# Attention with values three steps behind the scores, folds in the values' bank, a two-pass ternary rounding, and six row tiles

### What is the reference?

```python
# per layer, x: [16, 2048, 1024]
x = x + attn(layernorm(x))        # 16 heads of 64, LoRA on q and v, softmax, projection
x = x + ffn(layernorm(x))         # bitlinear gate, up, down; silu(gate) * up
def _weight_quant(w):
    scale = 1.0 / jnp.clip(jnp.mean(jnp.abs(w)), 1e-05)
    return jnp.clip(jnp.round(w * scale), -1.0, 1.0) / scale
def _act_quant(x):
    scale = 127.0 / jnp.clip(jnp.max(jnp.abs(x), axis=-1, keepdims=True), 1e-05)
    return jnp.clip(jnp.round(x * scale), -128.0, 127.0) / scale
```

### What does the change do?

Values: in each window the value products run up to three steps behind the scores, step group 1 has none of them, and the eviction of the last window's values is no longer waited for right behind its scores. VectorE evicts the denominator's half before the values. Folds go to bank 6 ahead of the window's first value product (one round a window). A ternary tile is made in two passes: scale, min with 1 and conversion to int16; then max with -1 into bf16; its store converts bf16 to fp8. Sums run three a window for 16 windows, ternary tiles up to three a window from window 16. Six row tiles in place of four; 8 half-tile projections in place of 12 between attention and the first gate/up group, and 16 in place of 12 behind it.

```diff
-NWS, NWQ = 4, 3
-TERN_W0, NA = 14, 35
+NWS, NWQ = 4, 2
+TERN_W0, NA = 16, 35
-NPA, NPJ = 8, 20
+NPA, NPJ = 8, 16
...
-    xr = [sb("xr0", [128, 2, C], F32, J1), sb("xr1", [128, 2, C], F32, Cb + 24576)]
+    xr = [sb("xr0", [128, 2, C], F32, J1), sb("xr1", [128, 4, C], F32, Cb + 16384)]
...
-    wtmp = sb("wtmp", [128, 2048], BF16, J2)
-    wtq = [sb(f"wtq{i}", [128, 2048], F8, o) for i, o in enumerate((J2 + 4096, J2 + 6144, HK + 8192))]
+    wti = [sb(f"wti{i}", [128, 2048], I16, J2 + 4096 * i) for i in range(NWQ)]
+    wtq = [sb(f"wtq{i}", [128, 2048], BF16, J2 + 4096 * i) for i in range(NWQ)]
...
-                mark(e.tensor_tensor(dst, PS[:, 7, :], wfs[buf][:, hs_], ALU.add), "fold", kind, j, rnd)
+                mark(e.tensor_tensor(dst, PS[:, 6, :], wfs[buf][:, hs_], ALU.add), "fold", kind, j, rnd)
...
-                mark(e.tensor_scalar(x, x, cl(c_wr + t), MAGIC, ALU.mult, ALU.add), "wtn", i, 0)
+                if i >= NWQ:
+                    e.wait_ge(*at(f"tq{i % NWQ}", i - NWQ))
+                mark(e.tensor_scalar(q, x, cl(c_wr + i // 16), 1.0, ALU.mult, ALU.min), "wtn", i, 0)
                 e.wait_ge(*at("wtn", i, 0))
-                mark(e.tensor_scalar(wtmp[:], x, MAGIC, 1.0, ALU.subtract, ALU.min), "wtn", i, 1)
+                mark(e.tensor_scalar(wtq[i % NWQ][:], q, -1.0, None, ALU.max), "wtn", i)
...
                 if w > 0:
+                    den_hi(w - 1)
                     values(w - 1)
-                    den_hi(w - 1)
...
                     norm_rec(w - 1)
-                    fold_at(w, 1)
+                    if s == 0 and w in FOLD:
+                        fold_round(*FOLD[w])
...
-                weights(w, 0)
-                fold_at(w, 2)
                 if j + 1 < NP:
                     qk_evict(j + 1, 2 * qw, 7)
                 pj_at(w, 2)
+                weights(w, 0)
                 for kt in (3, 5, 7):
                     ln2_at(w, kt)
+                den_lo(w)
                 weights(w, 1)
-                den_lo(w)
-                weights(w, 2)
...
                 if kt == 0 and w >= 1:
-                    e.wait_ge(*at("pvc", s, w - 1))
+                    if s == 0 and w in FOLD:
+                        e.wait_ge(*at("fold", *FOLD[w]))
+                    elif s == 0 and w == TERN_W0:
+                        e.wait_ge(*at("wmean", "m"))
+                    else:
+                        e.wait_ge(*at("pvc", s, w - 1))
...
-                if n >= 2:
-                    pv(n - 2)
-                    pv(n - 1)
-                bank7(*divmod(x, KT // 2))
+                if c == 0:
+                    if w > 0:
+                        pv(n - 3)
+                        pv(n - 2)
+                        ones(w - 1, range(12, 15))
+                        pv(n - 1)
+                        ones(w - 1, range(15, 16))
+                elif c == 1:
+                    qk_a(w, 1)
+                    extra(w, 1)
+                    bank6(w)
+                elif c == 2:
+                    qk_a(w, 2)
+                    pv(n - 4)
+                    pv(n - 3)
+                    pv(n - 2)
+                    extra(w, 2)
+                else:
+                    pv(n - 3)
+                    pv(n - 2)
...
```

More of the change, by code:

```diff
@@ L9 @@
 F8 = mybir.dt.float8e4
+I16 = mybir.dt.int16
 AF = mybir.ActivationFunctionType
@@ L48 @@
 NU = 48
-NWS, NWQ = 4, 3
-TERN_W0, NA = 14, 35
+NWS, NWQ = 4, 2
+TERN_W0, NA = 16, 35
 def sums(w):
-    n = lambda v: min(NU, v * 7 // 2 + v % 2)
-    return range(n(w), n(w + 1)) if w < TERN_W0 else range(0)
+    return range(3 * w, 3 * w + 3) if w < TERN_W0 else range(0)
 def terns(w):
-    n = lambda v: 2 * v + (v + 2) // 3
-    return range(n(w - TERN_W0), min(NA, n(w - TERN_W0 + 1))) if w >= TERN_W0 else range(0)
+    n = lambda v: min(NA, (v * NA + 12) // 13)
+    return range(n(w - TERN_W0), n(w - TERN_W0 + 1)) if w >= TERN_W0 else range(0)
 assert [i for w in range(32) for i in sums(w)] == list(range(NU)) == list(range(48))
 assert [i for w in range(29) for i in terns(w)] == list(range(NA))
+assert max(len(terns(w)) for w in range(32)) == 3
 HOST_AT = (1, 5, 7, 11, 13, 17, 19, 23, 25, 27, 29)
@@ L90 @@
 FOLD_ORDER = (("q", 2), ("p", 0), ("q", 3), ("p", 1), ("q", 4), ("p", 2), ("q", 5),
-              ("q", 6), ("p", 3), ("q", 7), ("p", 4), ("p", 5), ("p", 6), ("p", 7))
+              ("p", 3), ("q", 6), ("q", 7), ("p", 4), ("p", 5), ("p", 6), ("p", 7))
 FOLD = {}
 for _r in range(28):
-    _w = (_r + 1, 1) if _r < 13 else (_r + 2, 1) if _r < 27 else (28, 2)
-    FOLD[_w] = (*FOLD_ORDER[_r // 2], _r % 2)
-FOLD_IN = {v[:2]: w for (w, c), v in FOLD.items() if v[2] == 0}
+    FOLD[_r + 1 if _r + 1 < TERN_W0 else _r + 2] = (*FOLD_ORDER[_r // 2], _r % 2)
+FOLD_IN = {v[:2]: w for w, v in FOLD.items() if v[2] == 0}
 WF_PREV = {("q", 2): ("q", 0), ("q", 3): ("q", 2), ("q", 4): ("q", 3), ("q", 5): ("q", 4), ("q", 6): ("q", 5),
@@ L223, in build_once @@
     names = """cst_in bvb_in bp_in xs0 xs1 xs2 xs3 xs4 wf_q wf_p wf_r wt0 wt1 wp0 wp1 sq0 sq1 sp_st wv0 wv1 wk0 wk1 wq0 wq1
-        wst0 wst1 wst2 wst3 tq0 tq1 tq2 wsh0 wsh1 th0 th1 wha wp_in xr0 xr1 xr2 xr3 x2s0 x2s1 x2s2 x2s3 gs0 gs1 us0 us1
+        wst0 wst1 wst2 wst3 tq0 tq1 wsh0 wsh1 th0 th1 wha wp_in xr0 xr1 xr2 xr3 xr4 xr5 x2s0 x2s1 x2s2 x2s3 x2s4 x2s5 gs0 gs1 us0 us1
         ds0 ds1 ds2 ds3 rl_in0 rl_in1 xd0 xd1 y0 y1
@@ L249, in xr_tile @@
     def xr_tile(ti):
-        return xr[ti % 4 // 2][:, ti % 2, :]
+        x = ti % 6
+        return xr[0][:, x, :] if x < 2 else xr[1][:, x - 2, :]
     def units(w):
@@ L300, in sp @@
             e.wait_ge(*at("qkm", s, NP - 1, 7))
-            for ti in range(4):
+            for ti in range(6):
                 x_rows(e, s, ti)
             for k in range(GT):
-                x_rows(e, s, GT + k)
+                x_rows(e, s, 6 + k)
                 reload(e, s, 0, k)
@@ L310, in sp @@
                 h_load(e, 1)
-            for ti in range(2 * GT, KT - 2):
+            for ti in range(6 + GT, KT - 2):
                 x_rows(e, s, ti)
@@ L354, in w_load @@
         elif i >= NWS:
-            e.wait_ge(*(at("wred", i - NWS) if i - NWS < NU else at("wtn", i - NWS - NU, 1)))
+            e.wait_ge(*(at("wred", i - NWS) if i - NWS < NU else at("wtn", i - NWS - NU, 0)))
         landed(e.dma_start(out=wst[:, i % NWS, :], in_=WF[i % NU]), f"wst{i % NWS}", i)
@@ L395, in x_rows @@
     def x_rows(e, s, ti):
-        if ti >= 4:
-            e.wait_ge(*at(f"x2s{ti % 4}", s, ti - 4))
+        if ti >= 6:
+            e.wait_ge(*at(f"x2s{ti % 6}", s, ti - 6))
         elif s == 0 and ti == 2:
-            e.wait_ge(*at("wtn", NA - 1, 1))
+            e.wait_ge(*at("wtn", NA - 1, 0))
         landed(e.dma_start(out=xr_tile(ti), in_=X[s * N + ti * 128:s * N + (ti + 1) * 128, :]),
-               f"xr{ti % 4}", s, ti)
+               f"xr{ti % 6}", s, ti)
     def gate_up(e, s, g, fw):
@@ L417, in reload @@
         ti = g * GT + k
-        e.wait_ge(*at(f"x2s{ti % 4}", s, ti))
+        e.wait_ge(*at(f"x2s{ti % 6}", s, ti))
         if g == 0:
@@ L480, in pool @@
                                 landed(e.dma_start(out=wp[:, j, :], in_=WN["p"][j]), f"wp{j % 2}", j)
-                if s == 0 and (w, 1) in FOLD and FOLD[w, 1][0] == "q" and FOLD[w, 1][2] == 1:
-                    q_store(e, FOLD[w, 1][1])
-                if s == 0 and w == 28:
+                if s == 0 and w in FOLD and FOLD[w][0] == "q" and FOLD[w][2] == 1:
+                    q_store(e, FOLD[w][1])
+                if s == 0 and w == 29:
                     e.wait_ge(*at("fold", "p", NP - 1, 1))
@@ L542, in bias_add @@
             e.wait_ge(*at("bp_in", 0))
-        e.wait_ge(*at(f"xr{ti % 4}", s, ti))
+        e.wait_ge(*at(f"xr{ti % 6}", s, ti))
         mark(e.tensor_tensor(xr_tile(ti), xr_tile(ti), bpb[:], ALU.add), "bpa", s, ti)
@@ L550, in x2_store @@
         landed(e.dma_start(out=x2_tile(s, ti), in_=xr_tile(ti).rearrange("p (h f) -> p h f", h=2)),
-               f"x2s{ti % 4}", s, ti)
+               f"x2s{ti % 6}", s, ti)
     def act(e):
@@ L769, in norm_rec, with norm_spread @@
                 mark(e.reciprocal(x, x), "rec", s, w)
+            def norm_spread(w):
                 e.wait_ge(*at("rec", s, w))
                 mark(e.transpose(dsb[:, 1, :].rearrange("p (a b) -> p a b", b=32),
-                                 x.unsqueeze(2).broadcast_to([128, 16, 32])), "spr", s, w)
+                                 dsb[:, 0, 0:512:32].unsqueeze(2).broadcast_to([128, 16, 32])), "spr", s, w)
             def norm_out(w):
@@ L785, in wsum, with wtern @@
                                      apply_absolute_value=True), "wred", i)
[L787 to L796, removed]
+            def wtern(i):
+                q, x = wti[i % NWQ][:], wst[:, (NU + i) % NWS, :]
                 e.wait_ge(*at(f"wst{(NU + i) % NWS}", NU + i))
@@ L810, in wmean @@
                 e.wait_ge(*at("lodp", "wsum"))
```

(103 more changed lines are left out.)

### Where does the old version spend its time?

How to read it: one execution, slowest core, us unless ns; L and a number is a source line. 1 busy time by engine, 2 the same in 40 slices (tenths; PEclk the granted TensorE clock), 3 DMA queues, 4 the chain that set the end, 5 groups by cost and what they waited for, 6 DMA issues and landing times.

```text
span 2873.0 us, 48890 instructions; the slowest of 8 cores (2864.9 to 2873.0 us)
## 1 busy us (share of the span) xinstructions
PE 2719.9 (95%) x16917; PEld 1176.9 (41%) x16917; DVE 1575.8 (55%) x2623; ACT 1531.0 (53%) x1793; POOL 171.4 (6%) x178
## 2 busy tenths in 40 slices
PE   5999988988899999999999999999879999999998
PEld 2433333333344444444444333333334444444443
DVE  5677767775687727446453333333456572763541
ACT  2488888886354415223322999999833241431330
POOL 0000011102202000000000000000120100000000
PEclk9999999999999999999999999999989999999999
DMA  7477755555665332342561000000353333232323
GB/s 192 136 251 242 235 175 193 186 180 165 184 203 159 118 110 96 122 113 74 165 180 38 9 9 9 9 9 1 109 142 102 111 102 133 89 107 96 99 94 112
DMA packets 97673, 349.00 MB, mean 121 GB/s; under 512 B 10144, under 2 KB 14240, under 8 KB 82848
## 3 DMA queue, kind: packets, MB, share of 16 engines
q1 hardware_dynamic: 74944, 282.44, 31.0%
q0 software_dynamic: 22496, 63.45, 8.2%
HBM read 308.10 MB, written 50.33 MB: 125 GB/s over the span
## 4 chain that ended last, share of the span: by engine, by line
PE 78%; DVE 10%; issue 5%; DMA 4%; ACT 2%; DVEq 0%; POOL 0%; ACTq 0%; POOLq 0%; SPq 0%
PE ps_all L1293 28%; PE ps_all L1423 15%; PE ps_all L1181 8%; PE ps_all L1172 7%; PE ps_all L1198 7%; PE ps_all L1082 5%; PE ps_all L1095 3%; PE ps_all L1360 2%; PE ps_all L1397 2%; DVE wst L800 1%; DMA rl<-s_x 1%; DVE qk L692 1%; ACT exps L562 1%; PE ps_all L1102 1%; DMA wv<-w_v 1%
## 5 line engine op out<-in xcount | busy, mean ns | idle before, releaser
L562 ACT ACTIVATE exps<-ps_all 128x1024 bf16<-128x1024 f32 x1024 | 988.9, 1022 | 209.0 <-PE ps_all L1198 195.6
L1293 PE MATMUL ps_all<-gus,xi_fm 128*128 128x512 fp8e4 x4096 | 921.2, 380 | 28.8 <-DVE hbuf L902 28.8
L1293 PEld LDWEIGHTS ps_all<-gus,xi_fm 128*128 128x128 bf16 x4096 | 392.2, 98 | 471.7 <-issue 37.4
L582 ACT ACTIVATE silu<-ps_all,col 128x512 f32<-128x512 f32 x256 | 176.0, 688 | 760.0 <-PE ps_all L1293 759.7
L1423 PE MATMUL ps_all<-ds,hi_fm 128*128 128x512 fp8e4 x2048 | 450.8, 379 | 3.8 <-DVE hi_fm L1057 2.3
L1172 PE MATMUL ps_all<-exps,v_tm 128*64 128x512 bf16 x2048 | 328.8, 394 | 22.2 <-ACT exps L562 13.5
L1198 PE MATMUL ps_all<-qk 64*128 64x512 bf16 x2048 | 313.2, 383 | 5.6 <-ACT exps L562 3.5
L1423 PEld LDWEIGHTS ps_all<-ds,hi_fm 128*128 128x128 bf16 x2048 | 197.9, 98 | 234.3 <-issue 5.6
L1181 PE MATMUL ps_all<-exps,oneb 128*64 128x512 bf16 x2048 | 266.8, 380 | 25.2 <-DVE qk L692 22.9
L660 ACT ACTIVATE hqt<-hbuf,col 128x512 f32<-128x512 bf16 x256 | 202.5, 803 | 68.2 <-DVE hq L1045 68.2
L902 DVE SCALAR_TENSOR_TENSOR hbuf<-ps_all,col,silu 128x512 bf16<-128x512 f32 x256 | 191.4, 748 | 86.5 <-ACT silu L582 85.0
(11 more groups left out here) (105 smaller groups left out, 1875.8 us busy)
## 6 DMA issues: line engine op xcount, KB each, us to landing
wst<-w_ffn SPq DMA_DIRECT2D x83, 1024.0 KB, 6.2
gus<-s_g SPq DMA_DIRECT2D x64, 512.0 KB, 4.4
gus<-s_u SPq DMA_DIRECT2D x64, 512.0 KB, 5.3
ds<-s_d SPq DMA_DIRECT2D x128, 256.0 KB, 3.1
xs<-x SPq DMA_DIRECT2D x32, 512.0 KB, 5.8
xr<-x SPq DMA_DIRECT2D x32, 512.0 KB, 5.3
s_x<-xr POOLq DMA_DIRECT2D x32, 512.0 KB, 5.7
rl<-s_x SPq DMA_DIRECT2D x32, 512.0 KB, 5.8
```

What stands on the lines that cost most here:

```text
L562: mark(e.activation(ex_tile(n), PS[:, 2 * (n % 3):2 * (n % 3) + 2, :], AF.Exp, scale=ASCALE), "ex", s, n)
L582: mark(e.activation(silu[:, n % 2, :], PS[:, 2 * (n % 2), :], AF.Silu, scale=cl(c_gs + (g % 2) * GT + k)), "si", s, g, n)
L1293: m = e.matmul(PS[:, 2 * (n % 2) + u, :], xi_fm[:, g % 2, cc, k * 128:(k + 1) * 128], gus[:, fw % 2, u, cc * 512:(cc + 1) * 512], start=cc ...
```

### What were the times without the change?

| what | value |
|---|---|
| median of three runs | 2877.72 us |
| profiled execution | 2874.55 us |
| its span on the slowest core | 2873.0 us |
| TensorE matmul busy | 2719.9 us (95%) |
| VectorE busy | 1575.8 us (55%) |
| ScalarE busy | 1531.0 us (53%) |
| TensorE share of the chain that ended last | 78% |
| TensorE busy from 700 to 800 us, where attention gives way to the FFN | 82.58 of 100 us, clock 0.93 |
| TensorE busy in the same place of the second sequence, 2100 to 2200 us | 86.68 of 100 us, clock 0.95 |

### Faster or slower?

The kernel now needs 0.7% less time.

The changed kernel takes 2858.33 us (median) against 2880.54 us for the kernel before, measured beside it: ratio 0.993, 95% interval 0.9905 to 0.9955, so about 20 us faster. Some launches of either kernel run in a slower state, at a lower granted clock, and the ratio leaves these out. The profiled execution took 2854.97 us, its slowest core 2853.4 us.

A forecast was written before the change was run, and what follows sets the result against it. In attention TensorE and ScalarE were taken to limit in turns, VectorE deciding how well they mesh. Terms of -22 (evictions, folds), -4 (lagging values) and -10 us (FFN) gave 2878 - 36 = 2842 us, range 2818 to 2868.

The forecast's parts named there:

- 22 us of waits: First sequence's attention: evictions ahead of weight passes, folds off bank 7 and one pass fewer remove 22 of 29 us.
- values lagging three steps should save some 2 us a sequence: Attention, both sequences: fewer waits for exp and value evictions, some 2 us a sequence, -4 us in all.
- The warning on the other side: Ternary tiles: VectorE waits for slow converting stores with two buffers; 35 waits of 1.5 us give about 2894 us.
- The move to the FFN: Change to FFN: six row tiles unchain loads from stores, cutting TensorE's wait for gated products; 5 us a sequence, -10 us.
- The faster last pass: Ternary tiles on VectorE: last pass may get shorter, both its sides being two bytes wide; no size given.

### Why was the prediction right in its range and too large in its gain?

I forecast 2842 us, 36 us faster, with a range of 2818 to 2868. Measured were 2858.3 us and a ratio of 0.993, 20 us faster: inside the range, a little over half of the gain.

**The main cause of the gain: weight passes no longer hold up VectorE's evictions in the first attention stage, which fell from 596.9 to 568.5 us.** TensorE waited 21.0 us there for q/k evictions, which stood in VectorE's order behind passes of 1.22 us over weight tiles; after it waits next to nothing for them. Either half of the change does this. With the two-pass rounding alone the stage took 571.3 us, with the new order and the three old passes 568.3 us. With both, and stores that hold nothing up, it took 559.4 us. The windows with sums were helped by the order alone: 17.6 to 17.0 us, and still 17.6 us with the two-pass rounding alone. The order is several edits in one (lag, evictions ahead of passes, folds in the other bank), which no run took apart.

I had put 22 us of waits plus 2 us for the values against that stage; it gave 28.4. That these lie so close is luck, because two things that I had not in the sum offset each other. The change made a new wait in this stage too, for the copy of the denominator's second half: 21.0 us on the median core where there was almost none. So TensorE's idle time fell only from 51.8 to 37.6 us, half of what the stage gave. The other half does not show as idle time in the profile: a matmul's record lasts 0.38 us while eight in a row take 1.05, so records overlap, and a start that is late by less than this overlap leaves no gap. In twelve windows with sums and the same products, idle time fell by 1.4 us and the time by 6.2 us. Waits read off the rows before were thus a lower bound of what they cost.

**The step that failed: "values lagging three steps should save some 2 us a sequence".** In the second sequence, which of these changes only the order touches, the attention stage grew from 534.5 to 543.2 us. The waits that I counted did shrink: for exps from 8.4 to 7.3 us and for value evictions from 1.3 to nothing, on the median core. But I did not look at what the lag takes out of the gap between the denominator's last product and the next q/k product in the same bank. Two value steps, about 0.5 us together, used to cover, with two score steps, VectorE's 0.72 us copy; with them gone TensorE stands 0.51 us at the turn of each of 28 windows, 14.0 us in all. Moving the last products with ones ahead of two value products, with no work changed, took the stage to 531.8 us and the kernel to 2834.4 us. The turn thus cost 11.4 us.

A second cost that I had not in the sum are the waits that the change gave each product with ones. With the second sequence put back to the old order but with these waits kept, the stage took 541.9 us, 7.4 more than before; the projections' place adds under 1 us there, in the last windows. In the new order, taking fifteen of sixteen of the waits out gave 3.7 us back. So the new order without its turn wait is worth 2.7 us as it stands (531.8 against 534.5), and without the extra waits an estimated 6 to 10 us: 6.4 if they cost 3.7 us (528.1 against 534.5), 10.1 if they cost what they did in the old order (531.8 against 541.9, both with them). No run had both mended.

**The warning on the other side came true in part.** I wrote that VectorE might wait for the converting stores with two buffers for three, at 52 us if every tile waited. (My 2894 us for that case is 52 us on top of 2842; had the 52 us replaced the 22 gained, as I put it, it would have been 2916 us.) Eight of 35 tiles waited, 21.8 us, on the slowest core, and six to eleven tiles, 11.9 to 21.9 us, on the others. With three buffers and a store that converts nothing the first stage was 9.1 us shorter. With the two passes in the old spacing, three tiles over 10.4 us where the change has them over 8.2 us, almost no tile waited, so two buffers and the conversion were not enough for it; the bunching of tiles is part of the cause. The times at which the stores landed say that a third buffer alone would have ended the waits, but no run had it.

These waits also part the cores. TensorE stands for up to 3.97 us and finds its clock at half afterwards, between 380 and 660 us for 17.1 us in all on the slowest core and on one not at all. The length of the single stall seems to count more than the sum: another core had 21.9 us of store waits as well, but TensorE stood over 1.5 us only once, and its stage was 9.6 us shorter than the slowest core's. The metric takes the slowest core, which lost 5.1 us more against the median core than before.

**The move to the FFN: 10 us forecast, 6.2 measured** (644.5 to 642.6 us and 770.8 to 766.5 us). TensorE's wait for gated products there fell from 13.3 to 9.4 us in the first sequence and from 10.8 to 6.2 us in the second, on the median core, so the mechanism was seen, and each sequence got less than the 5 us that I gave it. No run took the row tiles apart from the projections, so their shares stay open.

In sum: 24 forecast against 28.4 in the first attention stage, 2 against -8.7 in the second, 10 against 6.2 at the FFN, and 1.0 us from the stretches ahead of and between the stages. From these 26.9 us go 2.3 because medians of stages do not add up to those of cores, and 5.1 for cores drifting apart, which I had not in the sum: about 19.6 us on the slowest core.

**The faster last pass was a right guess.** I said that it may get shorter with two bytes on both sides: it took 0.695 us from int16 to bf16, and 1.227 us from int16 to fp8 where the pass wrote fp8 itself. The Trainium skill, "VectorE: DVE Perf Modes", section "Side-by-side: where the cycles go for N=2048 bf16", gives about 693 ns for 2048 bf16 elements at four elements a cycle and 1224 ns at two; this case's rows, with int16 as the source, agree with both.

### What carries over to other kernels?

When two products take turns in one bank, list what stands on TensorE between the last write, the eviction and the next first write, and keep other work there for at least the eviction's time and its two hand-overs: here 0.19 us, 0.72 us for the copy and 0.14 us, against 0.55 us of score products. A lag that empties this gap costs a wait in every round. An engine that also feeds the critical one may wait for a store only where nothing needed stands behind it in its order: spread the tiles or give them a buffer more, even at the price of longer passes. And expect two cures of one wait not to add up: here they gave 25.6 and 28.6 us alone, and 37.5 us together once the stores held nothing up.

### What did the runs show of the hardware that I had not expected?

A wait for something that has long happened is not free on TensorE: a product with ones that waits for two semaphores started 0.65 us after its value step, and 0.54 to 0.55 us after it with one. And stalls on VectorE cost more than their length: after 3.97 us of idle time, behind a wait of 5.13 us on VectorE, eight matmuls on TensorE took 1.91 us in place of 1.05, at half of the full clock (1.2 in place of 2.4 GHz). On that core the granted clock fell to half four times between 380 and 660 us, each time where TensorE had stood still, for 2.4, 3.2, 4.0 and 2.5 us.
